# Three block lists instead of two in a routed feed-forward kernel, with the rank constants loaded earlier and the front part in another order

### What does this kernel compute?

```python
# L0 attention, on layernorm(x); ctx is 77 x 128 per batch
q, k, v = ln(x) @ wi, ctx @ wi, ctx @ wi
x = x + q + softmax(where(mask, q @ k.T / sqrt(128), -1e10)) @ v
# L0 routed feed-forward, E = 8, H = 352, top 2
xn = rms_norm(ln(x), norm_scale)
scores = xn @ w_router.T
_, ids = top_k(scores, 2)
c = take_along_axis(softmax(scores), ids)
val, gate = split(xn @ w_up[e].T)          # for the chosen experts only
y = (val * silu(gate)) @ w_down[e].T
x = x + ln(x) + sum(y[ids] * c)
```

### What does the change do?

- STAGE_BATCH goes from (1, 3) to (1, 2, 3), so there are three lists: blocks 0 to 8 after batches 0 and 1, 9 to 16 after batch 2, 17 to 38 after batch 3. TensorE's wait is for three lists.
- The transfer of m16 (the constants of the rank products) is issued ahead of the four transfers of up_sb.
- SyncE loads the first four blocks of the middle stage, then the spare rows, then the rest of that stage, then the last stage.
- All places in FRONT get new numbers, and the query products wait for their transposed input by name.

The table FRONT is cut here to the steps that are spoken of.

```diff
--- before.py
+++ after.py
@@ -33,7 +33,7 @@
 G = S // P
 PAIRS = K * T
 BLOCKS = (PAIRS + E * (P - 1)) // P
-STAGE_BATCH = (1, 3)
+STAGE_BATCH = (1, 2, 3)
 
 
 def full_blocks(pairs):
@@ -41,7 +41,7 @@
     return (pairs - E * (P - 1) + P - 1) // P
 
 
-STAGE_FROM = (0, full_blocks(K * S * (STAGE_BATCH[0] + 1)), BLOCKS)
+STAGE_FROM = tuple(0 if i == 0 else full_blocks(K * S * (n)) for i, n in enumerate(STAGE_BATCH)) + (BLOCKS,)
 REGION = T + P
 SPARES = E + BLOCKS - PAIRS // P
 SLOT_ROWS = E * REGION + (SPARES - E) * P
@@ -56,51 +56,51 @@
 SETUP_FROM, SCALE_AT, EXP_AT, WEIGHT_AT = 6, 14, 16, 18
 
 FRONT = dict(
-    t_x=(8.2, 10.0, 16.5, 19.7),
-    xt=(9.3, 12.6, 17.6, 21.5),
-    s=(11.3, 13.9, 18.7, 22.5),
...
-    rstd0=(6.3, 9.4, 16.0, 17.3),
...
-    exp=(14.1, 20.0, 23.1, 27.0),
...
-    rstd_x=(25.2, 30.0, 42.7, 68.6),
-    shift2=(26.5, 32.6, 44.6, 69.8),
-    xn=(28.4, 32.9, 45.0, 70.1),
-    choose=(29.8, 32.7, 41.5, 50.5),
-    prev=(9.5, 36.3, 45.3, 53.8),
...
-    pos=(35.5, 37.3, 46.5, 55.1),
-    hi=(10.0, 11.2, 11.8, 13.4, 15.6, 18.1, 18.8, 31.4),
-    lo=(10.9, 12.6, 14.3, 19.7, 21.4, 23.1, 32.3, 34.0),
-    total=(38.3, 55.7),
-    list=(39.3, 56.4),
-    spread=(41.5, 58.6),
-    wlist=(44.3, 59.1),
+    t_x=(8.7, 10.6, 14.4, 19.3),
+    xt=(9.9, 13.4, 15.6, 23.2),
+    s=(11.6, 15.4, 22.3, 33.3),
...
+    rstd0=(6.3, 9.4, 10.9, 17.0),
...
+    exp=(14.1, 20.0, 26.3, 36.1),
...
+    rstd_x=(27.0, 42.8, 44.6, 53.0),
+    shift2=(30.2, 44.4, 50.9, 58.9),
+    xn=(30.5, 44.7, 51.2, 59.2),
+    choose=(27.4, 38.3, 47.8, 53.0),
+    prev=(17.4, 41.4, 49.1, 53.7),
...
+    pos=(31.7, 42.4, 52.6, 57.9),
+    hi=(10.4, 11.2, 11.9, 12.7, 17.2, 18.0, 18.7, 21.4),
+    lo=(12.0, 13.7, 15.4, 18.1, 19.9, 21.7, 23.4, 25.1),
+    total=(43.4, 53.2, 59.1),
+    list=(44.5, 55.9, 59.8),
+    spread=(48.8, 58.0, 62.0),
+    wlist=(50.6, 58.6, 62.5),
     setup=(6.1,),
-    d0=(36.2, 38.8, 58.1, 71.9),
-    d1=(37.5, 40.1, 59.4, 73.2),
-    d2=(50.2, 41.4, 60.8, 74.5),
...
-    d7=(56.8, 49.0, 67.3, 81.2),
...
+    d0=(32.3, 46.5, 58.0, 68.6),
+    d1=(33.6, 47.8, 59.4, 69.9),
+    d2=(34.9, 49.1, 60.7, 71.2),
...
+    d7=(41.5, 56.7, 67.3, 77.8),
...
     setup_k1=(9.5,),
 )
 
@@ -364,10 +364,10 @@
             sp.dma_start(cst[:], consts).then_inc(s["consts_in"], 16)
             for n in range(2, B):
                 sp.dma_start(xg[n][:], tiles_in(x, n)).then_inc(x_in[n], 16)
+            sp.dma_start(m16[:], small).then_inc(s["small_in"], 16)
             for n in range(B):
                 part = slice(n * E // B, (n + 1) * E // B)
                 sp.dma_start(up_sb[:, part], up_t[:, part]).then_inc(up_in[n], 16)
-            sp.dma_start(m16[:], small).then_inc(s["small_in"], 16)
             sp.dma_start(ctx_sb[:], ctx).then_inc(s["ctx_in"], 16)
             sp.dma_start(down_sb[:, 0:HC - 1], down_t[0:(HC - 1) * P].rearrange("(c p) e d -> p c e d", p=P)
                          ).then_inc(s["down_in"], 16)
@@ -394,14 +394,17 @@
 
             ready(0)
             load_stage(0, 0, STAGE_FROM[1])
+            ready(1)
+            load_stage(1, STAGE_FROM[1], STAGE_FROM[1] + 4)
             sp.wait_ge(s["pads_at"], 1)
             for e in range(E):
                 row = sp.value_load(pad_row[0:1, e:e + 1], min_val=0, max_val=E * REGION - P)
                 sp.dma_start(slots_dram[bass.ds(row, P), :], spare_rows[e * P:(e + 1) * P, :]
                              ).then_inc(s["spare_out"], 16)
-            ready(1)
+            load_stage(1, STAGE_FROM[1] + 4, STAGE_FROM[2])
+            ready(2)
             sp.wait_ge(s["spare_out"], 16 * (E + 1))
-            load_stage(1, STAGE_FROM[1], STAGE_FROM[2])
+            load_stage(2, STAGE_FROM[2], STAGE_FROM[3])
             all_scattered(sp)
             for n in range(B):
                 if n >= 2:
@@ -587,6 +590,7 @@
 
             def queries(n):
 
+                pe.wait_ge(s["tr_sb"], tr_turn["x", n] + 1)
                 if n < 2:
                     pe.wait_ge(s["wi_c_sb"], 1)
                 else:
@@ -711,7 +715,7 @@
                               start=(c == 0), stop=(c == HC - 1))
                 last.then_inc(s["b_dn"], 1)
 
-            pe.wait_ge(s["list_done"], len(STAGE_BATCH))
+            pe.wait_ge(s["list_done"], 3)
             pe.wait_ge(s["down_in"], 32)
             pe.wait_ge(s["up_lo_done"], E)
             e_of = {0: expert_of(0), 1: expert_of(1)}
```

More of the change, by code:

```diff
@@ L58 @@
 FRONT = dict(
-    t_x=(8.2, 10.0, 16.5, 19.7),
-    xt=(9.3, 12.6, 17.6, 21.5),
-    s=(11.3, 13.9, 18.7, 22.5),
-    q=(12.3, 14.9, 32.3, 41.8),
-    stats=(4.6, 7.7, 9.3, 10.8),
-    rstd0=(6.3, 9.4, 16.0, 17.3),
-    std=(7.4, 10.5, 17.0, 18.3),
-    mask=(12.3, 14.8, 19.6, 25.2),
-    exp=(14.1, 20.0, 23.1, 27.0),
[L68 to L77, removed]
-    rstd_x=(25.2, 30.0, 42.7, 68.6),
-    shift2=(26.5, 32.6, 44.6, 69.8),
-    xn=(28.4, 32.9, 45.0, 70.1),
-    choose=(29.8, 32.7, 41.5, 50.5),
-    prev=(9.5, 36.3, 45.3, 53.8),
-    rank=(33.9, 36.6, 45.8, 54.4),
-    pos=(35.5, 37.3, 46.5, 55.1),
-    hi=(10.0, 11.2, 11.8, 13.4, 15.6, 18.1, 18.8, 31.4),
-    lo=(10.9, 12.6, 14.3, 19.7, 21.4, 23.1, 32.3, 34.0),
@@ L87 @@
-    total=(38.3, 55.7),
-    list=(39.3, 56.4),
-    spread=(41.5, 58.6),
-    wlist=(44.3, 59.1),
-    setup=(6.1,),
-    d0=(36.2, 38.8, 58.1, 71.9),
-    d1=(37.5, 40.1, 59.4, 73.2),
-    d2=(50.2, 41.4, 60.8, 74.5),
[L95 to L98, removed]
-    d7=(56.8, 49.0, 67.3, 81.2),
[L100 to L103, removed]
+    t_x=(8.7, 10.6, 14.4, 19.3),
@@ new lines @@
+    xt=(9.9, 13.4, 15.6, 23.2),
+    s=(11.6, 15.4, 22.3, 33.3),
+    q=(12.7, 16.5, 29.3, 31.6),
+    stats=(4.6, 7.7, 9.2, 10.8),
+    rstd0=(6.3, 9.4, 10.9, 17.0),
+    std=(7.4, 10.5, 19.7, 26.7),
+    mask=(12.6, 16.4, 24.9, 34.2),
+    exp=(14.1, 20.0, 26.3, 36.1),
+    f=(15.7, 21.6, 33.7, 37.7),
+    soft=(16.1, 22.1, 34.0, 38.0),
+    t_pr=(18.2, 24.4, 35.4, 40.3),
+    pt=(19.5, 25.7, 37.5, 41.6),
+    pv=(20.3, 27.2, 38.2, 43.9),
+    res=(22.2, 30.3, 41.1, 46.5),
+    t_x1=(23.4, 34.4, 42.4, 47.8),
@@ new lines @@
+    x1t=(24.6, 35.5, 43.5, 48.9),
+    router=(25.5, 36.5, 45.9, 49.7),
+    stats2=(23.3, 32.1, 42.9, 51.0),
+    rstd_x=(27.0, 42.8, 44.6, 53.0),
[3 more added lines that the diff above has]
+    prev=(17.4, 41.4, 49.1, 53.7),
+    rank=(31.0, 41.7, 51.4, 56.0),
+    pos=(31.7, 42.4, 52.6, 57.9),
+    hi=(10.4, 11.2, 11.9, 12.7, 17.2, 18.0, 18.7, 21.4),
+    lo=(12.0, 13.7, 15.4, 18.1, 19.9, 21.7, 23.4, 25.1),
+    total=(43.4, 53.2, 59.1),
@@ L104 @@
+    list=(44.5, 55.9, 59.8),
+    spread=(48.8, 58.0, 62.0),
+    wlist=(50.6, 58.6, 62.5),
+    setup=(6.1,),
+    d0=(32.3, 46.5, 58.0, 68.6),
+    d1=(33.6, 47.8, 59.4, 69.9),
+    d2=(34.9, 49.1, 60.7, 71.2),
+    d3=(36.3, 50.5, 62.0, 72.5),
+    d4=(37.6, 51.8, 63.3, 73.9),
+    d5=(38.9, 54.1, 64.6, 75.2),
+    d6=(40.2, 55.4, 66.0, 76.5),
+    d7=(41.5, 56.7, 67.3, 77.8),
+    set_s=(8.3,),
+    set_v=(8.4,),
+    set_s_sb=(8.9,),
+    set_v_sb=(9.0,),
     setup_k1=(9.5,),
```

### What does the profiler show before the change?

The page is one execution under the profiler, slowest core; times in us unless marked ns, Lnnn a source line. Parts: engine busy times, 40 slices in busy tenths (PEclk is TensorE's granted clock), DMA queues, the critical chain, the costliest instruction groups (busy, mean ns, idle before and its releaser), DMA issues.

```text
span 233.9 us, 4413 instructions
## 1 busy us (share of the span) xinstructions
PE 183.3 (78%) x1254; PEld 164.1 (70%) x1254; DVE 149.5 (64%) x589; ACT 113.0 (48%) x302; POOL 114.7 (49%) x136
## 2 busy tenths in 40 slices
PE   3609596968522089999999999999799678999971
PEld 2509485868420079889999999999688346788751
DVE  1742488996660047878788787777507976457942
ACT  2153699332100236555565777776300488555450
POOL 1486323468777677536885444444411211134380
PEclk9955957555555559999999999999999999589997
DMA  6998000011113424233222221210024400000023
GB/s 166 365 359 280 0 3 3 0 34 50 47 57 83 99 70 99 84 79 84 53 65 78 61 69 57 72 45 27 34 94 153 137 0 3 0 1 3 0 71 108
DMA packets 16304, 18.08 MB, mean 77 GB/s; under 512 B 2412, under 2 KB 13805, under 8 KB 16266
## 3 DMA queue, kind: packets, MB, share of 16 engines
q1 hardware_dynamic: 14010, 13.12, 19.6%
q0 software_dynamic: 2272, 4.69, 5.8%
HBM read 12.07 MB, written 6.73 MB: 80 GB/s over the span
## 4 chain that ended last, share of the span: by engine, by line
PE 48%; DVE 15%; DMA 9%; POOL 8%; SPq 7%; ACT 6%; issue 6%; DVEq 0%; POOLq 0%
PE bank L709 10%; POOL slots L473 7%; PE bank L700 5%; PE bank L692 5%; DMA m<-in_small 4%; PE bank L694 4%; PE bank L693 4%; PE bank L561 3%; PE bank L585 2%; PE bank L762 2%; DVE xg L1269 2%; SPq L400 2%; DMA yb<-y_rows 2%; SPq L399 2%; PE bank L681 1%
## 5 line engine op out<-in xcount | busy, mean ns | idle before, releaser
L489 POOL DMA_INDIRECT y_rows<-ys,dst_row x39 | 37.6, 965 | 34.7 <-DVE ys L1224 32.3
L473 POOL DMA_INDIRECT slots<-xr,pos x32 | 31.0, 969 | 14.6 <-issue 8.7
L692 PE MATMUL bank<-up_hi,rows_hi 128*128 x78 | 29.4, 377 | 8.2 <-DVE rows_lo L1217 8.1
L709 PE MATMUL bank<-down_sb,hid_t 128*128 (+1 forms) x234 | 32.7, 276 | 1.3 <-ACT hid_t L923 1.3
L434 POOL TENSOR_TENSOR rstd<-ve,power 128x4 f32<-128x4 f32 x16 | 16.8, 1053 | 31.9 <-DVE ve L1041 31.8
L709 PEld LDWEIGHTS bank<-down_sb,hid_t 128*128 128x128 f32 (+1 forms) x234 | 29.2, 191 | 2.5 <-issue 1.8
L923 ACT ACTIVATE hid_t<-bank 128x384 f32<-128x384 f32 x39 | 19.2, 492 | 16.3 <-PE bank L700 15.9
L693 PE MATMUL bank<-up_sb,rows_hi 128*128 x78 | 25.8, 331 | 0.0
L694 PE MATMUL bank<-up_hi,rows_lo 128*128 x78 | 25.8, 331 | 0.0
L919 ACT ACTIVATE xk<-bank 128x352 f32<-128x352 f32 x39 | 18.1, 463 | 15.7 <-PE bank L694 14.3
L1224 DVE COPY ys<-bank 128x128 f32<-128x128 f32 x39 | 11.3, 291 | 16.7 <-PE bank L709 16.7
(11 more groups left out here) (180 smaller groups left out, 409.2 us busy)
## 6 DMA issues: line engine op xcount, KB each, us to landing
up_sb<-in_up_t SPq DMA_DIRECT2D x4, 704.0 KB, 8.3
xb<-slots SPq DMA_DIRECT2D x39, 65.0 KB, 1.9
yb<-y_rows SPq DMA_DIRECT2D x4, 512.0 KB, 3.9
xg<-in_x SPq DMA_DIRECT2D x4, 256.0 KB, 4.9
down_sb<-in_down_t SPq DMA_DIRECT2D x1, 1024.0 KB, 12.8
out_rows<-xh SPq DMA_DIRECT2D x4, 256.0 KB, 2.3
y_rows<-ys,dst_row POOLq DMA_INDIRECT x39, 2.2
slots<-in_spare_rows SPq DMA_DIRECT2D x8, 65.0 KB
```

The lines of the kernel that those rows point to most:

```text
L473: pool.indirect_dma_start(out=slots_dram, out_offset=bass.IndirectOffsetOnAxis(ap=pos[:, n, at:at + 1], axis=0), in_=xr[n][:, t, :], in_of ...
L489: pool.indirect_dma_start(out=y_dram, out_offset=bass.IndirectOffsetOnAxis(ap=dst_row[:, b:b + 1], axis=0), in_=ys[b % RING][:], in_offset ...
L692: mm(dst[:, 0:H], rows_hi[par][:], w_hi, start=True, stop=False)
L709: last = mm(ht_bank[par][:, HP:HP + D], hid_t[par][0:kk, c * P:(c + 1) * P], down_sb[0:kk, c, bass.ds(e, 1), :].rearrange("p o c -> p (o c)"),
```

### What were the times without the change?

| | before |
|---|---|
| median of 3 runs | 235.73 us (234.54 to 237.36) |
| the profiled execution | 235.71 us, span 233.9 us |
| PE / DVE / ACT / POOL busy | 78% / 64% / 48% / 49% of the span |
| DMA moved | 18.08 MB, mean 77 GB/s |

### What happened to the run time?

Change in run time: -4.8%.

| | before | after |
|---|---|---|
| median | 235.46 us (234.54 to 237.36, 4 runs) | 225.17 us (222.45 to 228.43, 4 runs) |
| ratio | | 0.9515, 95% interval 0.9403 to 0.9626 |
| the profiled execution | 235.71 us, span 233.9 us | 225.01 us, span 223.2 us |

The change makes the kernel faster by 10.3 us. Single executions of a kernel can come out over 1.5% longer than its fastest; medians here count them and ratios leave them out (one of the four after).

A forecast was written before the change was run, and what follows sets the result against it. The serial front (attention, routing, block lists) before TensorE's first block product was taken as the bound: 235.7 - 8.0 - 8.1 + 3.8 - 2 = 221.4 us, given as 221 us, range 215 to 227.5 us.

The forecast's parts named there:

- The early wait: TensorE's 8.0 us wait for the rank constants' transfer: nearly all won by issuing it before the weight loads and reading later.
- The wait for the last normalisation: End of the front: TensorE's 8.07 us wait goes, as GpSimd's last rstd_x moves among batch 1's dispatches; 8.1 us won.
- The third list: An added list on VectorE, all of it on the path because TensorE waits for the last list; costs 3.8 us.
- Rows already landed: Dispatches start about 10 us earlier, so the first nine blocks' rows have landed when the list is done; some 2 us won.
- The block phase itself should change little.: TensorE's 39 blocks: little change in length, since dispatches end well before row transfers need them; no term in the sum.
- its other case: Fixed orders delay early batches, last list no earlier, middle-stage loads hold back spare rows; near 239 us, slower by over 1% 0.03.

### Why was the prediction right and where it missed?

The main cause of the 10.3 us: the new order of the front part starts the first block product at 69.99 us instead of 82.95 us, since TensorE's waits of 8.0 us for the constants and of 8.07 us for the last normalisation are gone from the front, and the third list takes 4.2 us back. Of these 13 us, 3.5 us are given back in the block phase, where eight stores of spare rows in a row on SyncE's queue hold back the rows of block 13. With those stores spread between the loads the kernel took 220.43 us, and the block phase, the time from the first block product to the last copy of `hid_t`, was 4.3 us shorter. The forecast was 221 us (215 to 227.5) and the measured time 225.17 us: direction and range were right, the size was too large by 4 us.

- The early wait, put at 8.0 us, nearly all of it won. At the choice for the last batch the changed kernel is 8.2 us earlier, so the size came out, in part by luck, as the mechanism was told wrong in part. With only the transfer of the constants moved ahead in the old kernel, ScalarE's wait for the weights took the place of the old wait, the first product came 4.5 us earlier and the time was 229.47 us. With the transfer put back behind the weights in the changed kernel it took 223.67 us, with no wait for the constants. It is the new order that wins this, not the transfer: TensorE reads the constants later (20.45 us instead of 17.92 us), and ScalarE's copies of the setup products stand ahead of its first copy of the weights (the copy of the score matrix at 8.14 us instead of 12.47 us). No run separates the two. A part of the 8.2 us is not in the sum of the prediction: in the old order two of VectorE's small operations in the choice of experts ran beside GpSimd's subtraction on the weights and took 1.31 and 1.59 us instead of 0.19 us each, 2.5 us in all, on the chain of waits that leads to the first block product. In the new order GpSimd has finished these subtractions by 27.9 us, and the operation that took 1.59 us takes 0.19 us for every batch. (Both orders have other such collisions: 1.31 us and 1.38 us for operations of 0.16 and 0.17 us before, 0.53, 0.75 and 0.88 us after.)
- The wait for the last normalisation, put at 8.1 us, 7.2 us won. TensorE's wait for rows_lo, the low halves of the first blocks' rows, went from 8.07 to 0.84 us: the mechanism as predicted, with a rest of 0.84 us that the sum left out. But the step is worth its 8 us only where the following rows are ready: with this move alone in the old kernel, the first product came 7.4 us earlier, the block phase grew by 6.8 us, TensorE waited 5.16 us for block 9's rows, and the time was 235.11 us, ratio 1.0015 (0.9974 to 1.0056).
- The third list, put at 3.8 us. It cost 4.2 us in the changed kernel, where the middle list delays the last one. The same kernel with two lists had its last list 4.4 us earlier and took 225.08 us, since only nine loads instead of thirteen then go ahead of the spare stores and TensorE waits 4.12 us for block 9.
- Rows already landed, put at 2 us. It was 1.8 us. Two waits for rows of 2.69 and 0.76 us are gone, but a gap of 1.93 us of TensorE without a wait that the profile names stands between the last list and the first transpose; before, this time lay within the wait for the rows. The dispatches started 13.7 us earlier, put at about 10.
- "The block phase itself should change little." This is the step that failed. It looked at the dispatches, which do end in time (the last starts at 78.63 us), and not at the queue of SyncE behind them. That queue has eight spare stores of about 1.3 us each, from 84.24 to 94.41 us, and TensorE needs block 13 at 94.8 us. It waited 2.27 us, the granted clock fell for the next block, and the block phase was 88.50 us long instead of 84.99 us. The prediction named the stores only in its other case.

With both waits taken out of the old order by the early transfer and the early last normalisation, the first product came at 70.00 us, as in the changed kernel, but the last copy 2.2 us later, and the ratio was 0.971 (from two runs) instead of 0.9515. So the two waits are most of the gain and not all of it.

The sum by the traces: -8.2 - 7.2 + 4.2 - 1.8 = -13.0 us at the first product, where the prediction's terms give -14.3 us, then +3.5 us in the blocks and -1.25 us after them, -10.7 us of span. The last 1.25 us are not explained: that part took between 63.4 and 66.4 us in the traces of eight kernels that don't differ in it.

Open stays whether the third list pays in this kernel by itself: without it the last copy came 1.9 us earlier, and the intervals of the two ratios (0.9563 to 0.967 and 0.9403 to 0.9626) overlap. Not tried was a kernel with two lists and spread spare stores.

### What carries over to other kernels?

An earlier start of the bound engine is worth only as much as its supply can follow: list what it consumes next, and for each the queue that brings it, with the time of all that stands ahead in that queue. When a wait ends on a late transfer, look at what the waiting engine's neighbours would wait for next before moving the transfer; here a new order, with the reader later and ScalarE's setup copies ahead of the weights, won 8.2 us at the choice for the last batch, and moving the transfer alone in the old order 4.5 us at the first block product. Transfers that nobody waits for soon belong between those that are waited for, one by one, not in a row.

### What did the runs show of the hardware?

A wait of 2.27 us in the middle of the blocks was followed by a stretch at a lower granted clock (0.83 over ten microseconds, products of 0.49 us instead of 0.32 us), and one of 0.82 us, in the kernel before, was not (1.00 from 92 to 107 us). The fall cost 1.55 us, more than half of the 2.6 us that the block with the wait lost. With the stores spread there was no wait, and the clock stayed at 1.00.

VectorE's operation on 128x32 values with two inputs in on-chip memory takes 0.19 us; beside GpSimd's subtraction it took up to 1.59 us. The timeline of the kernel before, both engines:

```profile
40.48 3.30 POOL L462 TENSOR_TENSOR up_sb<-up_sb,up_hi 128x704 fp32r<-128x704 f32 x2
...
40.89 1.31 DVE L1121 TENSOR_TENSOR eq<-sc,top 128x32 f32<-128x32 f32 x1
42.24 1.59 DVE L1122 TENSOR_TENSOR eq<-eq,cst 128x32 f32<-128x32 f32 x1
43.87 0.19 DVE L1108 TENSOR_REDUCE pick<-eq 128x4 f32<-128x32 f32 x1
```

The second of them ends at 43.83 us, just after GpSimd's pair of subtractions at 43.78 us, and the reduction that follows takes 0.19 us. The Trainium skill ("SBUF — State Buffer", Who interferes with whom) says that a VectorE instruction with two SBUF inputs contends with a GpSimd instruction that reads SBUF; the trace agrees, with 1.31 and 1.59 us against 0.19 us. Operations with one input were hit too: `ve<-mv`, 0.17 us elsewhere, took 1.38 us at 12.96 us in the kernel before, beside three such subtractions from 12.64 to 17.56 us.
